# A graph network's first slot-sum stage with its slice products moved between the pairs of sums

### Which function is being tuned?

```python
# L1_gnn: a sum over the edges into each node
out = jax.ops.segment_sum(msg, dst, num_segments=n) + b      # then relu, added to x
# L1_ffn: each node's weights over 64 slices in 8 heads, and the slice tokens
x_mid = x @ W_x + b_x
slice_weights = softmax((x_mid @ W_slice + b_slice) / temp, axis=-1)
slice_norm = slice_weights.sum(axis=2)
slice_token = einsum('bhnc,bhng->bhgc', x @ W_fx + b_fx, slice_weights)
```

### What was edited?

Sums of pairs take banks 0 and 1 in turn from the start, in both stages; before, the first five groups took seven or eight banks. The slice weights are folded through banks 6 and 7 instead of 0 and 1, and TensorE waits for the fold at the first `sums_turned`. Transposing a tile (`turn`) and its logits become two calls with a pair between them; the tokens come one group later; VectorE's `shift` and `normalise` move by a pair, and ScalarE's order follows. In the second stage the transposes (`turned`) come one pair ahead of the router's product (`routed`).

```diff
@@ -59,6 +59,12 @@
 def at_stage(g, o, starts):
 
     return starts.index(g - o) if g - o in starts else None
+
+
+def tile_at(g, o, t):
+
+    j = at_stage(g, o, BEGIN)
+    return STEPS[j][t] if j is not None and t < len(STEPS[j]) else None
 
 
 def roots_before(st):
@@ -188,10 +194,8 @@
         FROM_ROW, FROM_COL = BIG[:, 0:NT * D], BIG[:, NT * D:2 * NT * D]
         XTR = HT2[:, 0:KB * CW]
 
-        def sum_bank(st, n):
-            if n >= DONE_AT[0] * GRP:
-                return PB[n // 2 % 2]
-            return PB[(0, 1, 2, 3, 5, 6, 7)[n // 2 % 7]] if st == "a1" else PB[n // 2 % 8]
+        def sum_bank(n):
+            return PB[n // 2 % 2]
 
         def f0_bank(j):
             return PB[(2, 3, 4, 1, 5)[j]]
@@ -622,12 +626,11 @@
             def pair(st, n):
 
                 q = n // GRP % NG
-                wide = n < DONE_AT[0] * GRP
-                bank = sum_bank(st, n)
+                bank = sum_bank(n)
                 if n % GRP == 0:
                     pe.wait_ge(sem(f"slot_in{q}"), landed_before(st) + 16 * GRP * (n // BODY + 1))
                     pe.wait_ge(sem(f"{st}_oh"), n // GRP + 1)
-                pe.wait_ge(sem(f"{st}_acc"), BODY + max(0, n - ((12 if st == "a1" else 14) if wide else 2)))
+                pe.wait_ge(sem(f"{st}_acc"), BODY + max(0, n - 2))
                 for k in range(n, n + 2):
                     r, h = k % BODY, k // GRP % 2 * GRP + k % GRP
                     to = bank[:, k % 2 * D:(k % 2 + 1) * D]
@@ -667,12 +670,11 @@
                 pe.wait_ge(sem("ld_bias"), 16 * 5)
                 for b in range(KB):
                     for h in range(8):
-                        pe.matmul(PB[b][:, h * 64:h * 64 + 64], WXT[:, h * D + b * P:h * D + (b + 1) * P], WSL, start=True, stop=True)
+                        pe.matmul(PB[6 + b][:, h * 64:h * 64 + 64], WXT[:, h * D + b * P:h * D + (b + 1) * P], WSL, start=True, stop=True)
                 pe.wait_ge(sem(f"{st}_bxr"), 1)
                 for h in range(8):
                     mm = pe.matmul(PB[2][:, h * 64:h * 64 + 64], BXR[:, h * P:(h + 1) * P], WSL, start=True, stop=True)
                 mm.then_inc(sem(f"{st}_wxs"), 1)
-                pe.wait_ge(sem(f"{st}_fold"), 1)
                 pe.sem_inc(sem(f"{st}_tok"), AHEAD)
 
                 def push(first):
@@ -681,8 +683,6 @@
 
                 def logits(n):
                     t = n % CH
-                    turn(st, n // CH, t, 2, 1)
-                    push(n < 2)
                     pe.wait_ge(sem("xt"), tiles_before(st) + AHEAD + n + 1)
                     if n:
                         pe.wait_ge(sem(f"{st}_lgc"), n)
@@ -704,33 +704,49 @@
                         mm = pe.transpose(PB[7][:, b * P:(b + 1) * P], w[:, b * P:(b + 1) * P], IDENT[:, :])
                     mm.then_inc(sem(f"{st}_tok"), 1)
 
+                begun = False
                 for g in range(LONG):
-                    if g < GROUPS:
-                        pair("a1", g * GRP)
-                        push(g < BEGIN[0] + 4)
-                    j = at_stage(g, 1, BEGIN)
-                    if j is not None:
-                        if j:
-                            pe.wait_ge(sem(f"{st}_lgc"), STEPS[j][0])
-                        sums_projected("g1", j, 3, CH, 4)
-                    if g < GROUPS:
-                        for k in range(2, GRP, 2):
-                            pair("a1", g * GRP + k)
-                            push(g < BEGIN[0] + 4)
-                    for t in range(PAIR):
-                        j = at_stage(g, 2 + t, BEGIN)
-                        if j is not None and t < len(STEPS[j]):
-                            logits(STEPS[j][t])
-                            push(g < BEGIN[0] + 4)
-                    for t in range(PAIR):
-                        j = at_stage(g, 3 + t, BEGIN)
-                        if j is not None and t < len(STEPS[j]):
-                            tokens(STEPS[j][t])
-                            if STEPS[j][t] + 1 < NT:
-                                push(False)
-                    j = at_stage(g, 0, BEGIN)
-                    if j is not None:
-                        sums_turned("a1", "g1", j, 2, CH)
+                    for q in range(NG):
+                        if g < GROUPS:
+                            pair("a1", g * GRP + 2 * q)
+                            push(not begun)
+                        if q == 0:
+                            j = at_stage(g, 1, BEGIN)
+                            if j is not None:
+                                if j:
+                                    pe.wait_ge(sem(f"{st}_lgc"), STEPS[j][0])
+                                sums_projected("g1", j, 3, CH, 4)
+                            for o, t in ((4, 0), (5, 1)):
+                                n = tile_at(g, o, t)
+                                if n is not None:
+                                    tokens(n)
+                                    begun = True
+                                    if n + 1 < NT:
+                                        push(False)
+                            n = tile_at(g, 3, 1)
+                            if n is not None:
+                                turn(st, n // CH, n % CH, 2, 1)
+                                push(not begun)
+                        if q == 2:
+                            n = tile_at(g, 3, 1)
+                            if n is not None:
+                                logits(n)
+                                push(not begun)
+                            n = tile_at(g, 2, 0)
+                            if n is not None:
+                                turn(st, n // CH, n % CH, 2, 1)
+                                push(not begun)
+                        if q == 3:
+                            n = tile_at(g, 2, 0)
+                            if n is not None:
+                                logits(n)
+                                push(not begun)
+                            j = at_stage(g, 0, BEGIN)
+                            if j is not None:
+                                if j == 0:
+                                    pe.wait_ge(sem(f"{st}_fold"), 1)
+                                sums_turned("a1", "g1", j, 2, CH)
+                                push(not begun)
 
                 pe.wait_ge(sem(f"{st}_small_sb"), 1)
                 for h in range(8):
@@ -789,6 +805,9 @@
                         for t in range(m):
                             mm = pe.transpose(PB[2][:, b * 2 * P + t * P:b * 2 * P + (t + 1) * P], XS[:, (at + t) * D + b * P:(at + t) * D + (b + 1) * P], IDENT[:, :])
                     mm.then_inc(sem("tp"), m)
+
+                def routed(j):
+                    m, n, at = len(STEPS[j]), STEPS[j][0], STEPS[j][0] % 4
                     pe.wait_ge(sem("xt"), tiles_before("m2") + AHEAD + n + m)
                     for t in range(m):
                         for b in range(KB):
@@ -871,6 +890,8 @@
                         outputs(three, 2)
                     elif four is not None:
                         outputs(four, 4)
+                    if fresh is not None:
+                        turned(fresh)
                     if g < GROUPS:
                         pair("a2", n0 + 6)
                     if two is not None:
@@ -880,7 +901,7 @@
                     elif four is not None:
                         outputs(four, 5)
                     if fresh is not None:
-                        turned(fresh)
+                        routed(fresh)
                         hidden(fresh, 0)
                         hidden(fresh, 1)
                     if turn_now is not None:
@@ -1108,25 +1129,40 @@
                         to_xt(st, c + 1, j, 0, 1)
             root("g1", NC - 1)
             st = "t1"
-            sums_scaled("a1", 0, CH)
-            for j in range(NS):
-                sums_to_xt("g1", j, 2, CH)
-                chunk_root(st, j)
-                for n in STEPS[j]:
-                    t = n % CH
-                    if n == STEPS[j][0]:
-                        to_xt(st, n // CH, t, 2, 1)
-                    w = SW[:, t * 512:(t + 1) * 512]
-                    if n != STEPS[j][-1]:
-                        to_xt(st, (n + 1) // CH, (n + 1) % CH, 2, 1)
-                    act.wait_ge(sem(f"{st}_sub"), n + 1)
-                    act.activation(w, w, ACT.Exp).then_inc(sem(f"{st}_exp"), 1)
-                    if n == STEPS[j][-1] and j + 1 < NS:
-                        sums_scaled("a1", j + 1, CH)
-                    act.wait_ge(sem(f"{st}_tok"), AHEAD + n + 1)
-                    if n >= CH:
-                        act.wait_ge(sem(f"{st}_sws{t}"), 16 * (n // CH))
-                    act.activation(SWS[:, t * 512:(t + 1) * 512], PB[7][:, :], ACT.Copy).then_inc(sem(f"{st}_swt"), 1)
+
+            def slices_copied(n):
+                t = n % CH
+                act.wait_ge(sem(f"{st}_tok"), AHEAD + n + 1)
+                if n >= CH:
+                    act.wait_ge(sem(f"{st}_sws{t}"), 16 * (n // CH))
```

(42 more changed lines are left out.)

### What did one profiled run look like?

One profiled execution on the slowest core, in us unless ns is written; L12 is line 12 of the kernel. 1 busy time (PEld: TensorE's weight loads), 2 busy tenths in 40 slices (PEclk: granted clock), 3 DMA queues, 4 the chain that ended last, 5 costly groups with the idle time before them and its releaser, 6 DMA issues.

```text
span 3120.9 us, 35797 instructions
## 1 busy us (share of the span) xinstructions
PE 2283.9 (73%) x10838; PEld 1669.0 (53%) x10839; DVE 1660.5 (53%) x4554; ACT 560.2 (18%) x1127; POOL 1374.0 (44%) x1352
## 2 busy tenths in 40 slices
PE   1369935667776776725889888897688888884797
PEld 1347733434444443513677667675566666663576
DVE  2585314454555553733565656656466666667343
ACT  1333300111111111201222222232101001110232
POOL 7100036555656620065555665500667666663000
PEclk7679967888888886756899989998677777776899
DMA  6000133332333312164444443401333333330100
GB/s 185 30 14 15 40 88 86 88 88 83 90 87 89 93 41 95 45 204 120 113 117 114 120 123 104 119 8 51 90 86 90 88 88 87 88 85 13 31 17 25
DMA packets 118629, 252.73 MB, mean 81 GB/s; under 512 B 35507, under 2 KB 61485, under 8 KB 118494
## 3 DMA queue, kind: packets, MB, share of 16 engines
q0 software_dynamic: 70816, 206.43, 24.0%
q1 hardware_dynamic: 44462, 44.67, 4.5%
q10 hardware_dynamic: 3216, 0.01, 0.1%
HBM read 229.33 MB, written 21.43 MB: 80 GB/s over the span
## 4 chain that ended last, share of the span: by engine, by line
PE 48%; DVE 18%; issue 13%; another core or an unknown queue 12%; ACT 4%; DVEq 2%; SPq 1%; DMA 1%; POOL 1%; ACTq 0%; POOLq 0%
PE PB L940 7%; PE PB L805 6%; DVE ACC L1646 4%; PE PB L638 3%; PE PB L816 3%; PE PB L586 3%; PE PB L553 3%; PE PB L541 2%; PE PB L635 2%; PE PB L699 2%; PE PB L580 2%; PE PB L904 2%; PE PB L660 2%; PE PB L919 1%
## 5 line engine op out<-in xcount | busy, mean ns | idle before, releaser
L447 POOL DMA_INDIRECT BIG<-table,SRCI x832 | 854.5, 1027 | 742.0 <-DMA table<-ACC 252.5
L1646 DVE TENSOR_TENSOR ACC<-ACC,PB 128x256 f32 x832 | 349.3, 420 | 610.0 <-PE PB L635 199.6
L447 POOL DMA_INDIRECT BIG<-parts,SRCI x416 | 418.8, 1007 | 483.4 <-DMA parts<-BIG 212.8
L940 PE MATMUL PB<-BIG,WA 128*128 128x264 f32 x832 | 363.6, 539 | 90.2 <-DVE BIG L2017 66.6
L635 PE MATMUL PB<-BIG,OH 128*128 128x256 f32 x832 | 246.5, 426 | 127.5 <-DVE ACC L1646 98.0
L638 PE MATMUL PB<-BIG,OH 128*128 128x256 bf16 x1248 | 184.6, 290 | 117.1 <-DMA SW<-in_L_ffn_b 47.0
L2047 DVE TENSOR_TENSOR ACC<-ACC,PB 128x264 f32 x416 | 177.2, 426 | 137.3 <-PE PB L940 80.2
L635 PEld LDWEIGHTS PB<-BIG,OH 128*128 128x128 f32 x832 | 152.0, 204 | 160.8 <-issue 77.7
L805 PE MATMUL PB<-XT,WA 128*128 128x256 f32 (+1 forms) x832 | 219.3, 417 | 3.3 <-ACT HT L1151 3.3
L940 PEld LDWEIGHTS PB<-BIG,WA 128*128 128x128 f32 x832 | 168.0, 251 | 99.9 <-DVE ACC L2047 57.9
L638 PEld LDWEIGHTS PB<-BIG,OH 128*128 128x128 bf16 x1248 | 123.7, 103 | 179.6 <-issue 113.3
(11 more groups left out here) (452 smaller groups left out, 3388.4 us busy)
## 6 DMA issues: line engine op xcount, KB each, us to landing
BIG<-table,SRCI POOLq DMA_INDIRECT x832
BIG<-parts,SRCI POOLq DMA_INDIRECT x416
table<-ACC SPq DMA_DIRECT2D x10, 660.0 KB, 3.4
swtab<-HT SPq DMA_DIRECT2D x25, 256.0 KB, 2.3
BIG<-swtab SPq DMA_DIRECT2D x25, 256.0 KB, 4.1
parts<-BIG SPq DMA_DIRECT2D x5, 960.0 KB, 4.0
X<-in_x SPq DMA_DIRECT2D x1, 3072.0 KB
out<-X SPq DMA_DIRECT2D x4, 640.0 KB
```

Of the source, the lines that this page charges most:

```text
L447: g.indirect_dma_start(out=ring[:, k * width:(k + 1) * width], out_offset=None, in_=rows, in_offset=bass.IndirectOffsetOnAxis(ap=SRCI[:, n ...
L940: pe.matmul(PB[k % 4][:, 0:ROW], OH4[:, (q * GRP + k) * P:(q * GRP + k + 1) * P], G[:, (q * GRP + k) * ROW:(q * GRP + k + 1) * ROW], start ...
L1646: v.tensor_tensor(dst, dst, bank[:, k % 2 * D:(k % 2 + 1) * D], ALU.add).then_inc(sem(f"{st}_acc"), 1)
```

### What were the times without the change?

| what | value |
|---|---|
| median of 3 runs | 3134.65 us (3118.13 to 3136.48) |
| the profiled execution: time | 3122.62 us |
| its span in the profile | 3120.9 us |
| TensorE busy (matmuls) | 2283.9 us, 73% |
| VectorE busy | 1660.5 us, 53% |
| GpSimd busy | 1374.0 us, 44% |
| ScalarE busy | 560.2 us, 18% |
| mean granted TensorE clock | 0.82 of full speed |
| pairs of a1 (L635), first and last | 467.4 and 1166.0 us |
| pairs of a2 (L638), first and last | 1361.8 and 2067.7 us |

### What happened to the run time?

Run time went down by 2.5%.

The changed kernel takes 3042.77 us (median of 10 runs, 3031.12 to 3050.79) against 3119.95 us of the kernel before on the same chips (3104.09 to 3136.48): a ratio of 0.9748, 95% interval 0.9723 to 0.9772, about 77 us faster. The profiled execution took 3047.49 us, its span is 3045.8 us.

The account below looks back on a forecast made before the run. The prediction took hand-offs, with no engine full, to bound the first slot-sum stage, GpSimd's gathers being the next limit. It summed 117 - 15 - 25 - 2 = 75 us of gain to 3060 us, range 3015 to 3115 us.

Parts of the forecast that it names:

- 117 us of stops go, but 15 us stay where no pairs are left: First slot-sum stage, TensorE: waits for softmaxed weights (74.0 us) and copied transposes (42.8 us) mostly go; last two steps keep 15.
- 25 us are given back, since VectorE works in order and two banks keep TensorE a pair ahead at most: First slot-sum stage: 25 us of the gain lost to VectorE's 2 us softmax pieces between pairs and the two banks.
- The rival, that stops only move to the pairs: First stage: pairs wait for VectorE's longer pieces, the two-bank start stalls, giving 3150 us; slower by over 1% had chance 0.04.
- The gathers take 524 us, 120 us under the stage, and do not cut the gain off: First stage, GpSimd: 416 gathers at 1.26 us take 524 us, the next limit, about 120 us under the stage.
- The two-bank start costs 2 us, and the fold in other banks gives nothing: Stage start: two banks against the gathers cost some 2 us; the fold gains nothing, VectorE still ending it before first one-hots.
- The second stage moves by 5 us at most: Second slot-sum stage: TensorE is busy 641.76 of 769 us, and the earlier transposes change it by 5 us at most.

### Why was the prediction right?

It said 3060 us (3015 to 3115); 3042.77 us were measured. The direction and the main mechanism hold: stops in TensorE's order went away. One step of the argument failed and one term was mis-sized, and that the sum came out near is luck, since its errors cancel.

**The main cause: TensorE stood in program order for results that weren't ready, and no longer does.** In the first stage, from 521 us to the last pair, the stops for the softmaxed weights (64.3 us) and for the copied transposes (42.0 us) came to 106 us before; after, 2.0 us of the first and less than 1 us of the second are left. The stage got 61.5 us shorter, of 77 us in all. The same two waits and the length of the stage in every kernel that was measured with all its gathers, each from one profiled execution (the waits from 521 us on):

| kernel | weights, us | copies, us | first stage, us |
|---|---|---|---|
| before | 64.3 | 42.0 | 698.6 |
| before, two banks | 62.1 | 35.6 | 689.2 |
| changed, products at the end of the group | 19.6 | 28.2 | 659.0 |
| changed, tokens back | 49.8 | 2.3 | 657.9 |
| changed, transposes at the logits | 0.8 | 22.8 | 644.0 |
| changed | 2.0 | under 1 | 637.1 |
| changed, second stage's order back | 4.4 | 4.4 | 634.0 |
| changed, VectorE's order back | 19.4 | 6.5 | 630.4 |
| changed, seven or eight banks back | 3.9 | none | 627.3 |

With the slice tokens put back alone, into the group of their softmax, the kernel was 24 us slower than the changed one; with all products put back behind the last pair of a group, 30 us. With VectorE's order put back alone it was as fast (ratio 0.9743 to the kernel before, against 0.9748), so the new order on TensorE, with ScalarE's, is enough for the whole gain. With the transposes put back directly ahead of the logits it was as fast, within about 15 us. The stop for the weights is the part that the runs tie to the time, and not us for us: 49.8 us of it cost 24 us, and 19.4 us of it nothing that can be measured. The stop for the copies came back by half (22.8 us) and moved the time by nothing measurable either.

**"117 us of stops go, but 15 us stay where no pairs are left."** Of 74.0 + 42.8 = 117 us between 521 us and the end of the tokens, 8.5 + 0.8 = 9 us are left. The step holds; 15 us were a little too many. A stop of 10.7 us, for the transposed sums ahead of the layer's projection, is new.

**"25 us are given back, since VectorE works in order and two banks keep TensorE a pair ahead at most."** This term was mis-sized. 107 us of stops were removed; the last tokens behind the first stage started 1212.9 - 1147.4 = 65.5 us earlier; so about 42 us were given back. TensorE's wait for VectorE's adds went from 69 to 98 us, with 18.2 us beside it that have no releaser in the profile. The rival, that stops only move to the pairs, was in part true: it took 0.4 us of each us of stop, and left 0.6 us of gain.

**"The gathers take 524 us, 120 us under the stage, and do not cut the gain off."** This step failed. It compared GpSimd's issue time with the stage and left out what the gathers do to the others. The margin was not like for like either: 524 us are all 416 gathers, but the stretch of 645 us holds 352 instructions of GpSimd. With every second gather left out of the changed kernel, and all other work kept, the stage fell from 637.1 to 485.5 us, more than any other edit moved it. So in the changed kernel the gathers hold the stage up, though their issue fits into it. VectorE's waits for a releaser without a record, which all but vanish with half of the gathers (0.9 us), were 45.2 us in the kernel before and 94.5 us in the changed one. That this is why a removed stop was worth only part of itself is likely, but not shown: no run left gathers out of the kernel before.

**"The two-bank start costs 2 us, and the fold in other banks gives nothing."** For the fold the step holds: the first pairs started at 467.4 us before and 467.9 us after, as VectorE's fold still precedes the first one-hot. The fold itself came late because of the gathers: with half of them left out the first pair started at 448.2 us. For the banks it is right by themselves (the kernel before with the bank part alone: ratio 0.9979, 0.9953 to 1.0004) and wrong in the changed kernel, which took 3019.28 us without them, 23 us less. In the first stage the adds drift apart only behind the 41st, where both kernels have the same instructions. Why is not shown.

**"The second stage moves by 5 us at most."** Its first to last pair went from 705.9 to 698.6 us, 7.3 us, a little more than that. With its order put back alone the time was the same, 3041.76 us, though in the profiled executions the stage was 14 us longer; what the order is worth stays open.

Put together: 61.5 us in the first stage, 6.2 us between the stages (4.5 of them in the last tiles' tokens), 7.3 us in the second: 75 us of span. The forecast had the same 75 us, from other parts: it had 6 us too few for the removed stops, 17 us too few for what is given back, and nothing for the second stage. It took them from 3134.65 us; the ten runs of the kernel before have a median of 3119.95 us, which makes up most of the 17 us between forecast and result.

### What carries over to other kernels?

On an engine that works in order, put each product behind at least one unrelated piece of work after its input's producer, and check both ends: bringing the producer forward removed most of the same stop as putting the consumer later. Do not add up removed stops as a gain: here 1 us of stop was worth 0.6 us, and 22.8 us of one kind nothing measurable. An engine with room in its own busy time can still set the pace through what it does to the others; leaving half of its work out for one look tells whether it does, though not by which way.

### What did the runs show of the hardware?

Hand-offs from TensorE got slow while gathers were issued back to back, though not at once: in the changed kernel GpSimd was busy 7.67 of the 10 us from 480 to 490 us, and 13 adds ran in them. The slow hand-offs follow. In the kernel before, the last product of the fifth group starts at 490.05 us and VectorE's adds wait for products that TensorE's records have as done (timeline, "remote" is a releaser the profile has no record of):

```profile
490.05 1.24 PE L635 MATMUL PB<-BIG,OH 128*128 128x256 f32 x4
...
496.09 0.97 DVE L1646 TENSOR_TENSOR ACC<-ACC,PB 128x256 f32 x2 [3.28 <-remote]
...
505.25 0.98 DVE L1646 TENSOR_TENSOR ACC<-ACC,PB 128x256 f32 x2 [7.05 <-remote]
...
518.59 0.97 DVE L1646 TENSOR_TENSOR ACC<-ACC,PB 128x256 f32 x2 [12.36 <-remote]
520.07 2.08 DVE L1646 TENSOR_TENSOR ACC<-ACC,PB 128x256 f32 x4 [0.51 <-remote]
520.23 0.94 POOL L447 DMA_INDIRECT BIG<-table,SRCI  x1 [4.93 <-remote]
```

In the changed kernel the same place, with one pair at a time:

```profile
511.32 2.05 PE L638 MATMUL PB<-BIG,OH 128*128 128x256 f32 x4 [4.93 <-issue]
...
516.05 0.94 POOL L451 DMA_INDIRECT BIG<-table,SRCI  x1 [0.30 <-issue]
520.00 0.97 DVE L1682 TENSOR_TENSOR ACC<-ACC,PB 128x256 f32 x2 [8.83 <-remote]
520.05 0.95 POOL L451 DMA_INDIRECT BIG<-table,SRCI  x1 [3.06 <-remote]
```

From the start of a product to its add 8.7 us pass, and VectorE and GpSimd are released together, some 3 us after GpSimd's last gather. With half of the gathers (GpSimd then waits for TensorE 172 of 433 us) 1.4 us pass from the start of a product to its add:

```profile
476.54 0.95 POOL L453 DMA_INDIRECT BIG<-table,SRCI  x1 [0.30 <-issue]
...
478.39 1.13 PE L640 MATMUL PB<-BIG,OH 128*128 128x256 f32 x4
...
479.75 0.97 DVE L1684 TENSOR_TENSOR ACC<-ACC,PB 128x256 f32 x2 [0.30 <-PE PB L640]
```

In the first stage VectorE waited 45.2 us for such releasers in the kernel before and 94.5 us in the changed kernel, and 0.9 us, once, between 500 and 933 us with half of the gathers.

A long wait of this kind stands ahead of the stage, and the first pair comes behind it: VectorE waits for TensorE's products of the fold. In the changed kernel, with 32 gathers issued back to back, the last at 458.25 us:

```profile
438.99 3.62 PE L676 MATMUL PB<-WB 64*128 64x64 f32 x16
...
458.25 0.95 POOL L451 DMA_INDIRECT BIG<-table,SRCI  x1 [0.30 <-issue]
463.61 0.69 DVE L1738 TENSOR_TENSOR WA<-PB,WB 128x512 f32<-128x512 f32 x1 [30.51 <-remote]
```

and with half of the gathers, 16 of them, the last at 439.13 us:

```profile
439.13 0.95 POOL L453 DMA_INDIRECT BIG<-table,SRCI  x1 [0.30 <-issue]
440.27 3.62 PE L678 MATMUL PB<-WB 64*128 64x64 f32 x16
444.00 0.69 DVE L1740 TENSOR_TENSOR WA<-PB,WB 128x512 f32<-128x512 f32 x1 [9.42 <-PE PB L678]
```

VectorE goes on 21.0 us behind the recorded end of the products in the one, and 0.1 us behind it in the other. Whether the issue of the gathers or the traffic of their packets does it was not separated.

The Trainium skill, Perfetto Trace Analysis, section "Tensor Engine Instruction (MATMUL, LD_WEIGHTS)", says that the recorded end of a matmul is computed from its size, and that the semaphore update is pushed only when PSUM has acknowledged the bytes. These rows agree as far as they go: the record at 511.32 us ends at 513.37, and what waited for it went on at 520.0, 6.6 us later. What holds the update back these rows do not show.

The clock followed. These are the adds of the changed kernel by stretch (length, busy time and count of the adds, granted clock, DMA share and rate):

```profile
480.00:490.00 10.00, 5.47 (x13) 1.00 0.36 97
...
500.00:510.00 10.00, 1.27 (x3) 0.50 0.40 108
510.00:520.00 10.00, 0.84 (x2) 0.50 0.35 95
```

A granted clock of 0.50 is TensorE's lower level, 1.2 GHz of 2.4, and it came behind stops: TensorE was busy 8.15 us of the first of these stretches, and 4.75 us of the one from 490 to 500 us, where the granted clock was 0.81. In the kernel before it did nothing from 500 to 520 us, and there the granted clock was 0.50 too. The Trainium skill, TensorE: Matmul & The Clock Gate, section "Part 1: The HAM clock gate (the "warmup" mystery)", has 1.2 GHz as the state of an engine that was idle; the rows agree. So a stop can cost twice: four matmuls of 512 columns took 3.78 us behind a stop of 5.12 us and 1.94 us without one.
